# Gated cross-attention: scores of two heads under one maximum, key and query parts made from the banks, head order of the stacks turned, steps put in a new order

**Profiler page.** How to read it: one execution, slowest core, us unless ns; L and a number is a source line. 1 busy time by engine, 2 the same in 40 slices (tenths; PEclk the granted TensorE clock), 3 DMA queues, 4 the chain that set the end, 5 groups by cost and what they waited for, 6 DMA issues and landing times.

```text
span 160.8 us, 3533 instructions; the slowest of 8 cores (154.4 to 160.8 us)
## 1 busy us (share of the span) xinstructions
PE 137.7 (86%) x1320; PEld 101.6 (63%) x1320; DVE 116.1 (72%) x286; ACT 97.5 (61%) x193; POOL 78.1 (49%) x93
## 2 busy tenths in 40 slices
PE   4929667979999868999899999898928979999992
PEld 4919644657444635766565556555407969999992
DVE  1464778899889748386989789999797295995311
ACT  3026498977984454668977987787536079852000
POOL 2042532904940728597985879404699476000000
PEclk9985899999999975899999999999995799999999
DMA  4699999799986329940240000100000100001010
GB/s 123 144 211 282 283 405 305 189 347 288 310 211 158 92 45 369 298 101 4 63 198 0 4 2 0 63 0 0 4 0 0 57 4 2 4 0 32 24 35 29
DMA packets 8101, 18.83 MB, mean 117 GB/s; under 512 B 3066, under 2 KB 5114, under 8 KB 7060
## 3 DMA queue, kind: packets, MB, share of 16 engines
q1 hardware_dynamic: 8084, 18.61, 40.0%
HBM read 15.06 MB, written 0.46 MB: 97 GB/s over the span
## 4 chain that ended last, share of the span: by engine, by line
PE 63%; DVE 15%; ACT 9%; DMA 4%; issue 4%; SPq 2%; POOL 1%; DVEq 0%; ACTq 0%
PE ps_fill L491 27%; PE ps_score L589 8%; PE ps_fill L688 6%; PE ps_exp L617 6%; DMA gates<-g_f 4%; PE ps_pv L636 4%; PE ps_score L491 3%; PE ps_pv L521 3%; PE ps_fill L521 3%; DVE row_max L907 3%; DVE o_norm L927 2%; ACT work L785 2%; ACT values L740 1%; PE ps_exp L530 1%; PE ps_pv L646 1%
## 5 line engine op out<-in xcount | busy, mean ns | idle before, releaser
L907 DVE TENSOR_REDUCE row_max<-ps_score 112x1 f32<-112x375 f32 x64 | 33.3, 543 | 12.4 <-PE ps_score L589 12.2
L785 ACT ACTIVATE work<-ps_exp 125x448 f32<-125x448 f32 x48 | 23.8, 545 | 12.4 <-PE ps_exp L617 9.3
L365 POOL TENSOR_TENSOR wk_parts<-work 125x224 f32<-125x224 f32 x23 | 16.9, 748 | 16.4 <-ACT work L785 12.2
L491 PE MATMUL ps_fill<-ctx_t,wk_parts 128*128 128x375 f16 x96 | 17.4, 323 | 3.3 <-DVE wk_parts L898 2.9
L1050 POOL TENSOR_SCALAR w_raw<-w_raw,inverse_scale 128x1024 f32<-128x1024 f32 x16 | 19.9, 1249 | 0.4 <-DVE inverse_scale L944 0.4
L491 PE MATMUL ps_fill<-wv_parts,ctx_t 128*125 128x256 f16 x144 | 19.4, 288 | 0.0
L617 PE MATMUL ps_exp<-q_stack,k_stack 100*128 100x224 f16 x96 | 15.6, 267 | 3.2 <-issue 1.9
L589 PE MATMUL ps_score<-k_stage,q_stage 32*112 32x375 f16 x64 | 17.1, 381 | 1.3 <-DVE row_max L907 1.2
L491 PEld LDWEIGHTS ps_fill<-wv_parts,ctx_t 128*125 128x125 f16 x144 | 16.7, 144 | 1.7 <-issue 1.7
L803 ACT ACTIVATE x_normed<-w_raw 128x1024 f32<-128x1024 f32 x16 | 16.9, 1056 | 0.2
L491 PEld LDWEIGHTS ps_fill<-ctx_t,wk_parts 128*128 128x128 f16 x96 | 8.5, 97 | 9.9 <-issue 5.5
(11 more groups left out here) (125 smaller groups left out, 241.1 us busy)
## 6 DMA issues: line engine op xcount, KB each, us to landing
w_raw<-w1t SPq DMA_DIRECT2D x4, 1024.0 KB, 21.2
w_raw<-w2t SPq DMA_DIRECT2D x4, 1024.0 KB, 9.2
k_stack<-k_stage SPq DMA_DIRECT2D x24, 93.8 KB, 5.3
w_raw<-w_k SPq DMA_DIRECT2D x2, 512.0 KB, 12.5
w_raw<-w_q SPq DMA_DIRECT2D x2, 512.0 KB, 15.6
w_raw<-w_v SPq DMA_DIRECT2D x2, 512.0 KB, 19.4
w_raw<-w_o SPq DMA_DIRECT2D x2, 512.0 KB, 24.2
work<-ctx_in SPq DMA_DIRECT2D x3, 224.0 KB, 3.5
```

The source lines that it names most:

```text
L365: on.tensor_tensor(folds[:, i % PROBS, :], probs[:, i % PROBS, 0:NQ], probs[:, i % PROBS, NQ:2 * NQ], ALU.add).then_inc(step_done["fold", ...
L491: done = pe.matmul(out_ap, left(a, c), right(b, c), start=first and n == 0, stop=last and n == total - 1)
L785: on.activation(probs[:, i % PROBS, :], ps_exp[0:KR, i % 3, 0:2 * NQ], ACT.Exp, scale=EXP_SCALE).then_inc(exp_done, 1)
L907: on.tensor_reduce(row_max[:, c, t, s, j:j + 1], ps_score[0:HQ, i % 2, 0:KH], AX.X, ALU.max) \
```

**Old kernel.**

| what | us |
| --- | --- |
| time, median of 2 runs | 162.65 (162.48 to 162.82) |
| the profiled execution's own time | 162.54 |
| its span on the slowest core (core 2), and of all cores | 160.8, 154.4 to 160.8 |
| TensorE matmul busy | 137.7 (86%) |
| VectorE busy | 116.1 (72%) |
| ScalarE busy | 97.5 (61%) |
| GpSimd busy | 78.1 (49%) |
| mean granted TensorE clock, cores 0 to 7 | 0.967, 0.956, 0.936, 0.967, 0.967, 0.956, 0.936, 0.967 |

**Computes.**

```python
x = x + tanh(g_xattn[0]) * xattn(layernorm(x), ctx)      # x: 224 x 512, ctx: 750 x 512 per core
x = x + tanh(g_ffn[0]) * ffn(layernorm(x))
# xattn: q = layer_norm(query, gq, betq); c = layer_norm(context, gkv, betkv)
Q, K, V = q @ Wq + bq, c @ Wk + bk, c @ Wv + bv          # 16 heads of 32
attn = softmax(einsum('bhqd,bhkd->bhqk', Q, K) * 32 ** -0.5)
out = einsum('bhqk,bhkd->bhqd', attn, V) @ Wo + bo
# ffn: weights rounded to -1, 0, 1 by their mean absolute value, hidden width 2048
h = relu(x @ Wq1.T + b1); out = h @ Wq2.T + b2
```

**Modification.** Both matmuls of a score step write the two score banks, one head each, and one maximum reads both. The ring and its lifts are gone: the scales are chosen so that a bank holds key or query at the scale of the parts, and each part adds its bias itself, straight from the bank. GpSimd, which made some of these parts, makes none any more; a bank is free once its trailing part is made. Heads stand in the stacks in the order j * 4 + c in place of c * 4 + j, so that a transfer writes neighbouring rows of a partition in one piece. The second normalization uses a shorter refinement. All five step lists have a new order.

```diff
-Z_SCALE, W_SCALE, Y_SCALE = 16.0, 64.0, 4.0
-QK_SCALE, V_SCALE, M_SCALE = 4.0, 16.0, 16.0
-PSUM_TO_QK = QK_SCALE / (Z_SCALE * W_SCALE)
+Z_SCALE, W_SCALE, Y_SCALE = 2.0, 64.0, 4.0
+QK_SCALE, V_SCALE, M_SCALE = Z_SCALE * W_SCALE, 16.0, 16384.0
...
 PE_STEPS = """
...
-    warm.0 cx.0 cx.1 warm.1 cx.2 cx.3 k.0 cx.4 cx.5 cx.6 cx.7 k.1 k.2 k.3 k.4 xx.0 xx.1 xx.2 xx.3 k.5 k.6 k.7 q.0 q.1
-    score.0 score.1 q.2 score.2 score.3 q.3 score.4 score.5 k.8 score.6 score.7 k.9 score.8 score.9 k.10 score.10
+    score.0 q.2 score.1 q.3 score.2 k.8 k.9 score.3 score.4 k.10 score.5 k.11 score.6 k.12 k.13 score.7 k.14 k.15
...
-QK_LIFTS = [s for s in STEPS["act"] if s[0] in ("q", "k")]
-LIFT_AT = {s: n for lifts in (Z_LIFTS, QK_LIFTS) for n, s in enumerate(lifts)}
+LIFT_AT = {s: n for n, s in enumerate(Z_LIFTS)}
...
         def bank_freed(kind, i):
 
-            return {"q": q_lifted, "k": k_lifted, "v": v_ready, "mr": shift_rows, "thr": thr_step, "f1": h_lifted, "f2": out_ready}[kind], i + 1
+            if kind in ("q", "k"):
+                by, place = TAKEN_BY[kind + "_lo", i]
+                return step_done[kind + "_lo", by], place + 1
+            return {"v": v_ready, "mr": shift_rows, "thr": thr_step, "f1": h_lifted, "f2": out_ready}[kind], i + 1
 
...
+        def qk_part(eng, kind, i):
+
+            at = FILL_AT[kind[0], i]
+            eng.wait_ge(fill_ready, FILLED_AT[kind[0], i] + 1)
+            part = 0 if kind[2:] == "hi" else 1
+            if kind[0] == "q":
+                return (q_stage[:, part, i, :], ps_fill[:, at % 2, 0:NQ], qk_col[:, i:i + 1], q_stage[:, 0, i, :])
+            c, s = key_unit(i)
+            return (k_stage[:, part, c, half(s)], ps_fill[:, at % 2, 0:KH], qk_col[:, 4 + c:5 + c],
+                    k_stage[:, 0, c, half(s)])
...
-            elif kind == "q_hi":
-                eng.wait_ge(q_lifted, i + 1)
-                to, frm = q_stage[:, 0, i, :], qk_lift[:, LIFT_AT["q", i] % RING, 0:NQ]
             else:
-                c, s = key_unit(i)
-                eng.wait_ge(k_lifted, i + 1)
-                to, frm = k_stage[:, 0, c, half(s)], qk_lift[:, LIFT_AT["k", i] % RING, :]
+                to, frm, bias, _ = qk_part(eng, kind, i)
+                if by == "act":
+                    done = on.activation(to, frm, ACT.Identity, bias=bias)
+                else:
+                    done = on.tensor_scalar(to, frm, bias, None, ALU.add)
+                done.then_inc(step_done[kind, by], 1)
+                return
...
-            elif kind == "q_lo":
-                to, frm, hi = q_stage[:, 1, i, :], qk_lift[:, LIFT_AT["q", i] % RING, 0:NQ], q_stage[:, 0, i, :]
             else:
-                c, s = key_unit(i)
-                to, frm, hi = k_stage[:, 1, c, half(s)], qk_lift[:, LIFT_AT["k", i] % RING, :], k_stage[:, 0, c, half(s)]
+                to, frm, bias, hi = qk_part(eng, kind, i)
+                on.scalar_tensor_tensor(to, frm, bias, hi, ALU.add, ALU.subtract).then_inc(step_done[kind, by], 1)
+                return
...
-                eng.wait_ge(k_lifted, 2 * DC)
+                after(eng, "k_hi", *range(2 * DC))
...
-                                     minus_m[HC - 1 - r:HC - 1 - r + H, :]).then_inc(rows_set, 16)
+                                     minus_m[DC * (HC - 1 - r):DC * (HC - 1 - r) + H, :]).then_inc(rows_set, 16)
...
-                            sp.dma_start(stack[HD * n:HD * (n + 1), HC * cs.start + j:HC * cs.stop:HC, :],
+                            sp.dma_start(stack[HD * n:HD * (n + 1), DC * j + cs.start:DC * j + cs.stop, :],
                                          stage[HD * j:HD * (j + 1), part, cs, :]).then_inc(done, 16)
...
                 elif kind == "score":
 
 
-                    c, t, s, j = i // 16, i // 8 % 2, i // 4 % 2, i % 4
-                    if i % 16 == 0:
+                    c, t, s, pair = i // 8, i // 4 % 2, i // 2 % 2, i % 2
+                    if i % 8 == 0:
                         after(pe, "q_hi", c)
                         after(pe, "k_hi", *(u for u in range(2 * DC) if key_unit(u)[0] == c))
                     if i == 0:
                         pe.wait_ge(z_lifted_x, DC)
                         pe.wait_ge(z_lifted_c, 2 * DC)
-                    if i >= 2:
-
-                        pe.wait_ge(max_taken, i - 1)
-                    rows = slice(HD * j, HD * (j + 1))
-                    pe.matmul(ps_score[0:HQ, i % 2, 0:KH], q_stage[rows, 0, c, tile(t)], k_stage[rows, 0, c, half(s)],
-                              start=True, stop=True, tile_position=(HD * j, 0)).then_inc(score_ready, 1)
+                    if i:
+
+                        pe.wait_ge(max_taken, i)
+                    for b in range(2):
+                        j = 2 * pair + b
+                        rows = slice(HD * j, HD * (j + 1))
+                        pe.matmul(ps_score[0:HQ, b, 0:KH], q_stage[rows, 0, c, tile(t)], k_stage[rows, 0, c, half(s)],
+                                  start=True, stop=True, tile_position=(HD * j, 0)).then_inc(score_ready, 1)
                 elif kind == "mr":
 
...
-                    h = c * HC + j
+                    h = j * DC + c
...
-                elif kind in ("q", "k"):
-
-                    bank, n = filled(kind, i), LIFT_AT[kind, i]
-                    if n == 0:
-
-                        act.wait_ge(z_lifted_c, 2 * DC)
-                    if n >= RING:
-                        after(act, QK_LIFTS[n - RING][0] + "_lo", QK_LIFTS[n - RING][1])
-                    c, wide, done = (i, NQ, q_lifted) if kind == "q" else (4 + key_unit(i)[0], KH, k_lifted)
-                    on.activation(qk_lift[:, n % RING, 0:wide], bank[:, 0:wide], ACT.Identity, bias=qk_col[:, c:c + 1],
-                                  scale=PSUM_TO_QK).then_inc(done, 1)
...
-                    on.activation(q_stack[SPLIT_ROWS:STACK_ROWS, HC * i:HC * (i + 1), :],
+                    on.activation(q_stack[SPLIT_ROWS:STACK_ROWS, i:H:DC, :],
...
-                    on.tensor_scalar(x_z[:, i, :], x_res[:, i, :], rstd2[0:HQ, 3, i:i + 1], rstd2[0:HQ, 2, i:i + 1],
-                                     ALU.mult, ALU.add).then_inc(y_normed, 1)
+                    on.tensor_scalar(x_z[:, i, :], x_res[:, i, :], mean_var2[:, i, 0:1], rstd2[0:HQ, 3, i:i + 1],
+                                     ALU.subtract, ALU.mult).then_inc(y_normed, 1)
                 elif kind == "refine2":
                     dve.wait_ge(power2_ready, i + 1)
-                    refine(dve, on, rstd2[0:HQ, :, i:i + 1], rstd2_step, REFINE_STEPS * i, mean_var2[:, i, 0:1], norm2_ready)
+                    var, power, step, root = (rstd2[0:HQ, k, i:i + 1] for k in range(4))
+                    on.tensor_scalar(step, power, power, var, ALU.mult, ALU.mult).then_inc(rstd2_step, 1)
+                    dve.wait_ge(rstd2_step, 2 * i + 1)
+                    on.tensor_scalar(step, step, -0.5, 1.5, ALU.mult, ALU.add).then_inc(rstd2_step, 1)
+                    dve.wait_ge(rstd2_step, 2 * i + 2)
+                    on.tensor_scalar(root, step, power, None, ALU.mult).then_inc(norm2_ready, 1)
                 elif kind == "w_hi":
                     name, c = weight_ready(dve, i)
                     on.tensor_scalar(whl[name][:, 0, c, :], raw[name][:, c, :], W_SCALE, None, ALU.mult) \
...
-                    c, t, s, j = i // 16, i // 8 % 2, i // 4 % 2, i % 4
-                    dve.wait_ge(score_ready, i + 1)
-                    on.tensor_reduce(row_max[:, c, t, s, j:j + 1], ps_score[0:HQ, i % 2, 0:KH], AX.X, ALU.max) \
+                    c, t, s, pair = i // 8, i // 4 % 2, i // 2 % 2, i % 2
+                    dve.wait_ge(score_ready, 2 * i + 2)
+                    on.tensor_reduce(row_max[:, c, t, s, 2 * pair:2 * pair + 2], ps_score[0:HQ, :, 0:KH], AX.X, ALU.max) \
                         .then_inc(max_taken, 1)
```

More of the change, by code:

```diff
@@ L59 @@
 SP_STEPS = """
-    ctx.0 ctx.1 ctx.2 ctx.3 small.0 ctx.4 w.0 w.1 x.0 w.2 ff.0 w.3 w.4 ff.1 w.5 w.6 w.7 ff.2 rows.0 ff.3 ff.4 ks.0
+    ctx.0 ctx.1 ctx.2 ctx.3 small.0 ctx.4 w.0 w.1 w.2 x.0 w.3 w.4 ff.0 rows.0 w.5 ff.1 w.6 ff.2 ff.3 ff.4 ks.0 w.7
     qs.0 ff.5 ff.6 ks.1 ff.7 bo.0 b2.0 store.0 store.1 store.2 store.3
@@ L70 @@
[L70 to L74, removed]
@@ L75 @@
-    v.11 expo.36 expo.37 expo.38 pv.8 expo.39 expo.40 expo.41 expo.42 thr.1 expo.43 expo.44 op0.0 op1.0 op0.1 expo.45
-    pv.9 expo.46 expo.47 op1.1 pv.10 op0.2 pv.11 op1.2 op0.3 warm.2 op1.3 yt.0 f1.0 f1.1 f1.2 yt.1 f1.3 f1.4 f1.5 f1.6
-    f2.0 f1.7 f2.1 f2.2 f2.3
+    warm.0 cx.0 cx.1 warm.1 cx.2 cx.3 cx.4 cx.5 cx.6 k.0 cx.7 k.1 k.2 k.3 xx.0 xx.1 xx.2 k.4 k.5 xx.3 k.6 k.7 q.0 q.1
+    score.0 q.2 score.1 q.3 score.2 k.8 k.9 score.3 score.4 k.10 score.5 k.11 score.6 k.12 k.13 score.7 k.14 k.15
@@ new lines @@
+    score.8 v.0 score.9 score.10 mr.0 score.11 v.1 score.12 thr.0 expo.0 score.13 expo.1 expo.2 expo.3 score.14 v.2
+    expo.4 score.15 expo.5 expo.6 expo.7 pv.0 score.16 v.3 score.17 expo.8 v.4 score.18 expo.9 expo.10 mr.1 pv.1
```

(57 more changed lines are left out.)

7 lines of the change are left out of this document (removed).

**After the run.** Slower: a run takes 1.9% more time than it did.

| what | before | after |
| --- | --- | --- |
| time, median, us | 163.31 (162.11 to 166.63, 10 runs) | 166.24 (165.07 to 167.89, 11 runs) |
| ratio to before, 95% interval | | 1.0188 [1.0135, 1.0242] |
| profiled execution: its time; its spans by core | 162.54; 154.4 to 160.8 | 166.5; 158.5 to 164.7 |
| VectorE, GpSimd busy, slowest core | 116.1, 78.1 | 119.4, 61.3 |
| mean granted clock, all cores of the profiled execution | 0.956 | 0.939 |

The kernel became slower by 1.9%.

What follows compares the result with a forecast made beforehand. TensorE was taken to set the pace where the change acts, through key and value products and scores. Gains of 1 + 1 + 1.9 + 1.7 + 0.3, about 6 us, gave 156.8 us, between 152 and 162.

Steps and rivals of the forecast that it cites:

- the order is neutral: All five step lists: the sum gave the new order no term of its own, so no cost.
- Maxima: Row maxima on VectorE: 64 become 32 at 0.95 us each, about 3 us less work, 1 us on the path.
- Scores in pairs: Score products on TensorE: adjacent pairs of different row groups bring perhaps 1 us more.
- The first logits: Unnamed 1.88 us wait at 55.79 us, taken for stack transfers: most of it goes, 1.9 us in the sum.
- The clock: TensorE's granted clock of 0.72 for 12 us from the first logits costs 3.4 us; half comes back, 1.7 us.
- The rival: Fill banks freed late, pairs and maxima not overlapping: 0.3 us for 16 fills or pairs, low clock kept, 166 us; slower 0.11.
- the 11% case: Whole kernel: the change makes it slower, chance 0.11.
- The second normalization: Second normalization: one short VectorE step less, 0.3 us gained.

**Why the prediction was wrong.**

**Outcome and main cause.** Forecast was 156.8 us with 70% for a gain; measured was 166.24 us, 1.9% slower than before. Two things made it slower, and neither had a term in the sum. The larger is the new order of the steps: all the changed code with the old order took 163.9 us, with the new order 166.2 us. The two were not measured side by side (before took 164.3 us beside the first and 163.3 beside the second), but beside the first the new order with the part up to the first logits regrouped took 167.3 us. Between the old and the new order the span of a core grew by 2.8 us, 2.7 of them as loss to TensorE's low clock (span times one minus granted clock: 7.4 to 10.1 us, a way of booking that does not say what caused the low clock). The smaller is the making of key and query parts straight from the banks: in the old order, the kernel with everything but them took 162.0 us and the one with them 163.9, 2.2 us more at full clock.

**The step that failed.** The step is that the order is neutral, a term put at nothing without a reason. The prediction treated the order of the lists as neutral: it priced operations removed and moved, and took the savings off a schedule that it thought would stay as it was. In place of nothing the order cost 2.3 us. The new lists are another schedule. VectorE's busy time, off which the maxima were to take about 3 us, rose in the mean of the cores from 117.0 us before to 118.0 with all the changed code in the old order, which hands it GpSimd's trailing parts of keys and queries, and to 119.5 in the new order, which also hands it seven folds and five accumulations that GpSimd had (of 48 and 28). The new order also puts three of GpSimd's rounding steps right behind the first power of the second normalization.

**Maxima: size right, VectorE's total not.** 0.95 us was forecast for a maximum over 750 columns and 0.937 measured; their sum fell from 33.3 to 30.0 us, as forecast. Paired scores and maxima alone took the kernel before to 161.9 us, 0.993 of it [0.987, 1.000]: about 1 us, where the sum had 1 us for the maxima and 1 us for the scores. That it came by less work of VectorE is not shown, for VectorE was busy 117.6 us in that kernel and 117.0 before.

**Scores in pairs: the saving was there and went into waits.** One more microsecond of TensorE was forecast. The score products took 12.2 us of TensorE in place of 16.9 (means of the cores), but TensorE idled 5.6 us in front of them in place of 1.2, since the next pair waits for the maximum of the last. In the new order neither shows in the time: taking the pairs apart again in the kernel after left it at 166.8 us.

**The first logits: the wait went, the delay grew.** The prediction took the unnamed 1.88 us of the slowest core for the stack transfers and booked it as a gain; before had such a wait on three cores of eight. With paired scores alone the wait stood on all eight cores, and on one of them the trace names the transfer (`DMA q_stack<-q_stage`, 2.33 us), so the reading was likely right. With all the changed code in the old order the wait was gone on every core, and that kernel, at 163.9 us, was not faster for it: the 1.9 us were not to be had. In the new order the delay even grew, from first score to first logits 23.3 us in the mean where before had 19.6. The new order puts 13 pairs there in place of 12, four of them crowded behind the first value fill, between weight splits and trailing parts of VectorE. Regrouping them, with one pair moved behind the first logits, brought 19.3 us, and the stage behind took 4.3 us more: 167.3 us in total. So earlier first logits were worth nothing here, against the forecast as much as against the theory that I formed after the result, that the crowd of scores ahead of them was the cost.

**The clock: wrong sign.** Half of 3.4 us was to come back because the wait before the drop would go. It went, and the drop stayed: the clock from 56 to 68 us was 0.91 in the mean of the cores before, 0.82 with all the changed code in the old order, where no core waits for its first logits, and 0.73 after. Over the whole span the loss was 8.1 us before, 7.4 with the code in the old order and 10.1 after. These are two stretches of core 3, first all the changed code in the old order:

```profile
core 3: us, PE busy (x) PEld busy (x) DVE busy (x) ACT busy (x) POOL busy (x), PEclk, DMA share, GB/s
...
56.00:68.00 12.00, 10.02 (x70) 7.43 (x68) 7.74 (x14) 8.57 (x18) 8.25 (x10) 0.86 0.52 154
...
132.00:150.00 18.00, 17.89 (x266) 17.59 (x264) 11.06 (x27) 9.22 (x31) 2.19 (x2) 1.00 0.03 9
```

and then the same code in the new order:

```profile
56.00:68.00 12.00, 10.81 (x70) 7.58 (x70) 5.94 (x10) 7.27 (x15) 5.57 (x8) 0.72 0.83 227
...
132.00:150.00 18.00, 17.91 (x277) 17.75 (x276) 11.47 (x28) 12.05 (x36) 4.61 (x4) 0.93 0.01 3
```

A low clock also falls into the feed-forward part now (0.93 from 132 to 150 us), where TensorE is busy all the time and pays in full. In the old order it fell on the 60 filler products ahead of that part, here on core 0 of the kernel before and on core 5 of the kernel after:

```profile
116.40 5.64 PE L521 MATMUL ps_pv<-ident 128*128 128x128 f16 x60
...
121.59 3.51 PE L525 MATMUL ps_pv<-ident 128*128 128x128 f16 x60
```

This divides all eleven profiled kernels. In the four with the old order behind the first logits the fillers took 4.2 to 5.8 us and the clock from 132 to 150 us was 1.00 on every core; in the seven with the new one the fillers took 3.51 us on every core and the clock from 132 to 150 us was 0.86 to 0.95 in the mean. In sum it costs little: from the last logits to the end the new order took 48.5 us, the old one with the same code 47.9.

What brings the clock down stays open. On core 3 the first drop follows two waits for maxima of 1.10 and 0.65 us. The Trainium skill, "TensorE: Matmul & The Clock Gate", section "A second HAM failure mode: psum-queue depth-cycling", tells of a kernel whose short idles between groups of products bring the clock down again and again. The waits on core 3 are short too, but that they are the cause here is not shown, and one run speaks against it: with the pairs taken apart in the kernel after, the idle time in front of scores fell from 5.6 to 2.5 us, and the loss was 10.7 us.

**The rival had the smaller cause right.** The prediction's strongest way to the slower side was banks that come free only with the trailing part, and pairs and maxima that no longer overlap: it gave 0.3 us for each of 16 fills or pairs, and 166 us (16 x 0.3 = 4.8 us on top of 162.65 would be 167.5, so some saving is left unsaid in it). A fill does wait for a trailing key part in the old order, 1.7 or 1.8 us in two waits on every core, and not in sixteen. In the kernel after, one fill waits 1.4 us on every core, but not for a trailing key part alone: on core 4 that part is done at 34.92 us, and the fill starts at 36.30, just after VectorE has finished parts of the fill's own input (36.20). The kernel ended at 166.2 us. It was the 11% case; but most of the loss came by the order, which the rival did not have, so the number was met by luck. The Trainium skill, "GPSIMD Engine Reference", section "Key points", says that GpSimd can't access PSUM, which is why these parts could not stay with it once they read the bank; no run here shows this.

**The second normalization: nothing.** 0.3 us was forecast for one step less. Its steps from power to root took 0.78 us before and 0.75 after. The new order cost more around it: the power of the first half waited 1.5 us behind two of GpSimd's rounding steps, and the normalization next to three more took 1.70 us where it had taken 0.55. From the first half's residual to its first feed-forward product it was 7.9 us after, 6.5 before and 6.6 with all the changed code in the old order (means of the cores). Yet moving the power ahead of the rounding made it 10.0 us and the kernel 169.0 us, because VectorE was then held for 4.98 us.

**What stays open.** Which steps carry the order's 2.3 us, and why its loss is one to the low clock. With the old order up to the twelfth pair of scores and the new one from there the kernel took 167.3 us, so they lie behind, or in how the two parts fit; nothing finer was isolated. That it lies in one place is itself not shown: three edits to the new order moved the loss from stage to stage, and none removed it. The placement of the parts from the banks is mine in the old order, and another might cost less than 2 us.
